# Feed-forward, attention, feed-forward on eight cores: W1's first half loaded ahead of the second sequence, and a new written-out order for every engine

## The chip, the cores and the metric

One Trainium2 chip, all 8 cores. Every core runs the same program on its own 4 of the 32 sequences, and no core talks to another. The metric is the device time in microseconds (us) of the slowest core.

## The reference

```python
def mole(x, W, b, A, Bm, Rw):                      # 3 experts of rank 8
    gates = softmax(x @ Rw)                        # per token, over the experts
    zg = einsum('bsd,edr->ebsr', x, A) * gates
    return x @ W + b + (1 / 8) * einsum('ebsr,erh->bsh', zg, Bm)
def ffn(x): return mole(relu(mole(x, W1, b1, A1, B1, R1)), W2, b2, A2, B2, R2)    # 128 -> 512 -> 128
def attention(x):                                  # 16 heads, features of 16, values of 8
    A = tril(phi(q) @ phi(k).T)                    # phi(q).phi(k) = 1 + s + s*s/2, s = q.k/4
    return ((A @ v) / rowsum(A)) @ Wo
x = x + 0.5 * ffn(layernorm(x))                    # x: (32, 256, 128), float32
x = x + attention(layernorm(x))
x = x + 0.5 * ffn(layernorm(x))
```

## The kernel before

A core holds its 4 sequences (0 to 3) of 256 tokens in SBUF for the whole run. Three stages follow each other per sequence: `ff1`, `att` and `ff2` (classes `FeedForward` and `Attention`, both on top of `Norm`). A product in near-float32 precision is made of three fp16 products: a value is split into a high part (copied to fp16 by ACT) and a low part (value minus high part, by DVE). So each result of TensorE (PE) is read twice, first by ACT, then by DVE.

What the names mean:

- `stats`, `mean_var`, `rstd`, `norm`: LayerNorm of a sequence. DVE makes the statistics (L82, L87, L90), POOL the power of -0.5 (L113, or L116 with the shift L119), DVE (L94) or ACT (L104) the normalised rows. `xT` transposes them on PE, `xT_hi` and `xT_lo` split them.
- `hidden_hi/lo(s, k)`, `adapters1(s, k)`: half k of the first layer of sequence s and its expert part; `z1`: the expert and gate columns. `logits`, `exps`, `gates` (DVE, ACT, DVE, L217 to L245) make the softmax gates, for up to two items at once (a "round"); `zsT` transposes the gated values (PE L325) for the adapters. `h_hi` (ACT L278) and `h_lo` (DVE L252) split the hidden layer. `second_hi/lo`, `adapters2`: the second layer; `residual` (DVE L257) or `y_out` with POOL's `residual` (L281, L293) adds it to x.
- `project_hi/lo(b, which)`: queries or keys; `qk_hi`, `qk_lo`, `hi_again` (ACT L483, DVE L436, ACT L486 or DVE L440) lay their parts side by side; `stack(b, which, half)` transposes those on PE (L562) and copies them out (L489 on ACT, L443 on DVE). `v`, `v_hi`, `v_full`, `v_lo`: the values.
- `scores(b, k)`: two heads' scores, `square(b, k)`: their polynomial, in one pass of ACT over 768 columns (L500), 32 in all; `mask` (POOL L518); `head_sums`, `sums`, `ytok`, `normalise`, `yT`, `output`: the rest of attention.

Nothing schedules at run time: each engine has its list of calls written out in its own block, with semaphore waits between them, and works through it strictly in that order. PSUM has 8 banks; tables (`"xT": [0, 3, 6, 3]` and so on) say which bank each result takes. SP issues all loads in one queue, in the order of its list. Before the first real matmul, and in some gaps after it, PE multiplies a tile of zeros (`warm_up`, L1390), whose result nobody reads. The head of DVE's list, around which the change moves things, is:

```python
dve.wait_ge(x_in[0], 16)
f1.stats(0)
dve.wait_ge(ff1.stats, 1)
f1.mean_var(0)
dve.wait_ge(ff1.rstd, 1)
f1.norm(0)
dve.wait_ge(x_in[1], 16)
f1.stats(1)
dve.wait_ge(w1_hi, 1)
low_part(m.w1l[:, 0:256], m.w1h[:, 0:256], first_in[:, ZW + 0:ZW + 256], WS, w1_made)
```

Of the kernel before, what the change touches and what calls it, by code (L numbers as in the profile page):

```python
# [53 lines left out]
class Norm:  # L54


    def __init__(self, nc, ctx, name, mem):
# [15 lines left out]
        self.xn_act = sem("xn_act")  # L73

# [35 lines left out]
    def gpsimd(self, e, ops):  # L110
# [12 lines left out]
        ops.rstd, ops.rstd_and_shift = rstd, rstd_and_shift  # L123
# [244 lines left out]
class Attention(Norm):  # L368


    def __init__(self, nc, ctx, name, mem, banks):
# [10 lines left out]
        self.hi_again_act = sem("hi_again_act")  # L382
        self.stack_ps = sem("stack_ps")
# [128 lines left out]
    def gpsimd(self, e):  # L512
# [8 lines left out]
        ops.mask = mask  # L521
# [96 lines left out]
def program(nc, x, first, stack1, second, stack2, attention, out):  # L618
    with ExitStack() as ctx:
# [5 lines left out]
        def sem(name):  # L625
            return ctx.enter_context(nc.semaphore(name))
# [19 lines left out]
            for w in (m.awh, m.awl))  # L646
# [55 lines left out]
        def _(sp):  # L702
# [26 lines left out]
        def _(pool):  # L729
# [73 lines left out]
            a.mask(1, 6)  # L803
            pool.wait_ge(att.squares, 16)
# [19 lines left out]
            pool.wait_ge(ff2.variance, 2)  # L824
            f2.rstd(1)
# [5 lines left out]
            a.mask(3, 2)  # L831
            pool.wait_ge(att.squares, 28)
# [10 lines left out]
            f2.rstd(2)  # L843
# [8 lines left out]
        def _(dve):  # L852
# [998 lines left out]
```

## Time and profile before

| | |
|---|---|
| time, median of 3 runs | 99.26 us (99.22 to 99.53) |
| the profiled execution's own time | 100.08 us |
| its span, first to last instruction of the slowest core (core 5) | 98.4 us |
| spans of the eight cores | 96.6 to 98.4 us |
| busy on core 5 | PE 87.3, DVE 76.5, ACT 66.5, POOL 35.7 us |

The profiled execution took 1.7 us more than its span, for what lies around the program. Times in the rows are us from the start of the span. A busy PE says that a matmul was in flight, not that PE was at its peak.

### The profile page before, as it was taken

The numbers are of one execution on the slowest core, as the hardware profiler recorded it, in microseconds if no ns is written. First come the engines' busy times: TensorE is split into PE (matmuls) and PEld (weight loads), VectorE is DVE, ScalarE is ACT, GpSimd is POOL, SyncE is SP. The second block draws the span as 40 slices with busy tenths as digits, with TensorE's granted clock in tenths as the row PEclk, the third lists the DMA queues.
The fourth block names the chain that finished last, engine by engine and source line by source line (L and its number), as shares of the span: only waits on it lengthen the run. The fifth ranks groups of instructions, "written<-read, shape, count | busy, mean of one in ns | idle before, by whom it ended". The sixth has DMA issues, their size and how long they took to land.

```text
span 98.4 us, 2776 instructions; the slowest of 8 cores (96.6 to 98.4 us)
## 1 busy us (share of the span) xinstructions
PE 87.3 (89%) x1117; PEld 64.9 (66%) x1117; DVE 76.5 (78%) x269; ACT 66.5 (68%) x130; POOL 35.7 (36%) x74
## 2 busy tenths in 40 slices
PE   4979839989989989899999999999999999999550
PEld 1336628977588775656688567666568997799420
DVE  4359989479959999996868426988978997986971
ACT  6943597522768799979989989899971423565230
POOL 4502370400402005787523773379950202000220
PEclk9999996699999999999999999999999999999998
DMA  2798000000000000000000000000000000000014
GB/s 62 111 280 260 1 3 7 0 0 0 0 0 13 0 0 0 7 0 0 0 7 0 0 7 0 0 10 0 0 7 0 0 7 0 0 0 0 7 54 160
DMA packets 1965, 2.46 MB, mean 25 GB/s; under 512 B 224, under 2 KB 1600, under 8 KB 1952
## 3 DMA queue, kind: packets, MB, share of 16 engines
q1 hardware_dynamic: 1952, 2.28, 8.2%
q8 instruction: 9, 0.15, 0.6%
q14 instruction: 4, 0.03, 0.1%
HBM read 1.76 MB, written 0.52 MB: 23 GB/s over the span
## 4 chain that ended last, share of the span: by engine, by line
PE 50%; DVE 30%; ACT 6%; DMA 5%; POOL 3%; issue 2%; SPq 1%
PE ps L528 26%; PE ps L302 14%; PE ps L562 6%; DMA first_in<-first 5%; DVE ff_hl L252 4%; DVE qk L436 2%; DVE att_bn L82 2%; DVE x_sb L257 2%; DVE ff_zs_sb L245 2%; PE ps L532 2%; DVE att_xn_sb L94 1%; PE ps L325 1%; PE ps L597 1%; DVE q_stack L443 1%; DVE k_stack L443 1%
## 5 line engine op out<-in xcount | busy, mean ns | idle before, releaser
L500 ACT ACTIVATE G<-ps 128x768 f32<-128x768 f32 x32 | 24.3, 823 | 1.1 <-PE ps L528 1.0
L518 POOL TENSOR_SCALAR_AFFINE_SELECT G<-G 128x512 f32<-128x512 f32 x32 | 20.2, 643 | 12.0 <-ACT G L500 11.5
L528 PE MATMUL ps<-G,vf 128*32 128x256 f32 (+1 forms) x256 | 12.9, 330 | 0.0
L278 ACT ACTIVATE ff_hh<-ps 128x512 f16<-128x512 f32 x16 | 8.9, 593 | 4.4 <-PE ps L302 4.3
L302 PE MATMUL ps<-w2h,ff_hh 128*128 128x155 f16 x64 | 11.3, 246 | 0.0
L252 DVE SCALAR_TENSOR_TENSOR ff_hl<-ps,ff_hh 128x512 f16<-128x512 f32 x16 | 10.5, 683 | 1.0 <-ACT ff_hh L278 0.9
L302 PE MATMUL ps<-w2l,ff_hh 128*128 128x155 f16 x64 | 11.2, 246 | 0.0
L528 PEld LDWEIGHTS ps<-G,vf 128*32 128x32 f32 x256 | 6.9, 109 | 4.6 <-issue 1.0
L562 PE MATMUL ps<-ident,qk 128*128 128x128 f16 x128 | 8.8, 220 | 0.3 <-ACT G L500 0.3
L293 POOL TENSOR_TENSOR x_sb<-x_sb,ff_y_sb 128x256 f32<-128x256 f32 x3 | 2.2, 723 | 19.0 <-ACT ff_y_sb L281 19.0
L528 PE MATMUL ps<-q_stack,k_stack 64*128 64x128 f16 (+1 forms) x128 | 8.7, 246 | 0.2
L302 PE MATMUL ps<-ff_xh,w1h 128*128 128x256 f16 x32 | 7.8, 273 | 0.8 <-DVE w1l L857 0.7
L562 PEld LDWEIGHTS ps<-ident,qk 128*128 128x128 f16 x128 | 7.4, 98 | 1.5 <-issue 0.8
L113 POOL TENSOR_TENSOR ff_rs<-ff_ve,neg_half 128x2 f32<-128x2 f32 x6 | 4.1, 695 | 10.7 <-DVE ff_ve L90 10.7
L272 ACT ACTIVATE ff_ex<-ff_lg 128x12 f32<-128x12 f32 (+1 forms) x9 | 1.9, 212 | 8.8 <-DVE ff_lg L221 8.6
L302 PE MATMUL ps<-ff_xh,w1l 128*128 128x256 f16 x32 | 7.8, 272 | 0.0
L1390 PE MATMUL ps<-warm 128*128 128x512 f16 (+1 forms) x21 | 6.7, 452 | 1.2 <-DVE warm L859 1.2
L302 PE MATMUL ps<-w2h,ff_hl 128*128 128x155 f16 x64 | 7.2, 238 | 0.0
L325 PE MATMUL ps<-ident,ff_zs_sb 128*96 128x128 f16 x32 | 4.0, 226 | 3.6 <-DVE ff_zs_sb L245 3.6
L302 PEld LDWEIGHTS ps<-w2h,ff_hh 128*128 128x128 f16 x64 | 6.7, 105 | 0.4 <-ACT ff_hh L278 0.2
L302 PEld LDWEIGHTS ps<-w2l,ff_hh 128*128 128x128 f16 x64 | 6.7, 105 | 0.1
L528 PEld LDWEIGHTS ps<-q_stack,k_stack 64*128 64x128 f16 x128 | 4.0, 94 | 3.9 <-issue 1.9
(130 smaller groups left out, 219.3 us busy)
## 6 DMA issues: line engine op xcount, KB each, us to landing
x_sb<-x SPq DMA_DIRECT2D x4, 128.0 KB, 3.5
out_x<-x_sb SPq DMA_DIRECT2D x4, 128.0 KB, 1.8
aw_in<-attention SPq DMA_DIRECT2D x1, 384.0 KB, 5.4
second_in<-second SPq DMA_DIRECT2D x1, 310.0 KB, 5.0
stack_in<-stack SPq DMA_DIRECT2D x1, 192.0 KB, 4.7
first_in<-first SPq DMA_DIRECT2D x1, 141.5 KB, 4.7
first_in<-first SPq DMA_DIRECT2D x1, 128.0 KB, 4.7
stack_in<-stack SPq DMA_DIRECT2D x1, 48.0 KB, 5.0
```

What stands on the lines that cost most here:

```text
L82: last = e.bn_stats(self.bn[:, s, t, :], self.x_tile(s, t))
L113: e.tensor_tensor(self.rs[:, s, :], self.ve[:, s, :], self.m.neg_half[:, :], ALU.pow).then_inc(self.rstd, 1)
L252: e.scalar_tensor_tensor(out=self.hl[:, s, cs, :], in0=self.hidden_bank(s, k), scalar=0.0, in1=self.hh[:, s, cs, :], op0=ALU.max, op1=ALU. ...
L278: e.activation(self.hh[:, s, 2 * k:2 * k + 2, :], self.hidden_bank(s, k), ACT.Relu).then_inc(self.h_hi, 1)
L293: e.tensor_tensor(xs, xs, self.y_sb[:, s, :], ALU.add).then_inc(self.done_pool, 1)
L302: return e.matmul(out, lhsT, rhs, start=start, stop=stop, skip_group_check=True)
L325: last = e.transpose(self.zsT_bank(layer, s)[:, t * P:(t + 1) * P], self.zs_sb[:, r, i, t, :, :].rearrange("p k c -> p (k c)"), m.ident16[ ...
L500: e.activation(m.G[:, k, :, 0:SW], self.score_banks(b, k), ACT.Square, bias=1.0, scale=0.25 / (WS * WS)).then_inc(self.squares, 1)
L518: e.affine_select(out=g, in_=g, compare_op=ALU.is_ge, fill=0.0, base=0, pattern=[[0, SP], [1, P]], channel_multiplier=-1).then_inc(self.ma ...
L528: return e.matmul(out, lhsT, rhs, start=start, stop=stop, skip_group_check=True, **kw)
L562: last = e.transpose(self.stack_bank(b, which, half)[:, n, t * P:(t + 1) * P], rows, m.ident16[:, :])
L1390: pe.matmul(m.ps[:, 7, 0:columns], warm[:, 0:P], warm[:, 0:columns], start=True, stop=True, skip_group_check=True)
```

## The change

SP issues the first half of W1 (with the gate and expert columns; 141.5 KB) second, and x of sequence 1 third; before, these two stood the other way round. Everything else of the change is order, place and bank: the lists of PE, DVE, ACT and POOL are rewritten from the first statistics to the last residual, the tables of banks too. Some pieces change their engine: on ACT now and no longer on DVE are `hi_again(1, 0)` and `(3, 1)`, four stack copies, `f2.norm(2)` and five zsT copies; on DVE and no longer on ACT are `a.norm(0)`, three `v_full`, two `sums`, three stack copies and three zsT copies; `f1.residual(1)` and `(2)` go over ACT and POOL, `(3)` over DVE. Two functions for POOL are defined and never called. In ff1 `zsT` and `adapters2` of sequences 2 and 3 are issued amid the scores of attention. The dummy matmuls: 13 of 512 columns at the start as before, then 12 of 256 columns where there were 8; four of them now lie in the second layer of ff1.

```diff
             load_x(0)
+            sp.dma_start(first_in[:, 0:ZW + HID // 2], first[:, 0:ZW + HID // 2]).then_inc(first_there, 16)
             load_x(1)
-            sp.dma_start(first_in[:, 0:ZW + HID // 2], first[:, 0:ZW + HID // 2]).then_inc(first_there, 16)
...
             f1.mean_var(0)
+            dve.wait_ge(x_in[1], 16)
+            f1.stats(1)
+            dve.wait_ge(ff1.stats, 2)
+            f1.mean_var(1)
             dve.wait_ge(ff1.rstd, 1)
             f1.norm(0)
-            dve.wait_ge(x_in[1], 16)
-            f1.stats(1)
...
-                [2, 4, 6, 1, 1, 5, 5, 2],
+                [3, 0, 3, 0, 4, 0, 3, 3],
```

PE's list from the end of ff1's gates on, as it now stands (the last dummy matmuls, the entry into attention):

```python
f1.second_lo(2, 0)
warm_up(1, 4)
pe.wait_ge(att.xn, 1)
pe.wait_ge(ff1.y_read, 1)
a.xT(0)
pe.wait_ge(ff1.h_hi, 6)
f1.second_hi(2, 1)
pe.wait_ge(att.xT_hi, 1)
a.project_hi(0, 0)
```

**Place 1: DVE's list from the first statistics on.** `ff_bn`, `ff_mv`, `ff_ve` are LayerNorm's, `ff_xn_sb` the normalised rows, `w1l` and `b1s` low parts of weights, `ff_xl` the low part of a sequence's transposed rows. Before:

```order
L82 BN_STATS ff_bn<-x_sb 128x6 x2
L87 BN_AGGR ff_mv<-ff_bn 128x2 x2
L90 TENSOR_SCALAR ff_ve<-ff_mv 128x2
L94 TENSOR_SCALAR ff_xn_sb<-x_sb,ff_mv,ff_rs 128x128 x2
L82 BN_STATS ff_bn<-x_sb 128x6 x2
L857 SCALAR_TENSOR_TENSOR w1l<-first_in,w1h 128x256
L87 BN_AGGR ff_mv<-ff_bn 128x2 x2
L90 TENSOR_SCALAR ff_ve<-ff_mv 128x2
L212 TENSOR_TENSOR ff_xl<-ps,ff_xh 128x256
```

Now:

```order
L83 BN_STATS ff_bn<-x_sb 128x6 x2
L88 BN_AGGR ff_mv<-ff_bn 128x2 x2
L91 TENSOR_SCALAR ff_ve<-ff_mv 128x2
L83 BN_STATS ff_bn<-x_sb 128x6 x2
L88 BN_AGGR ff_mv<-ff_bn 128x2 x2
L91 TENSOR_SCALAR ff_ve<-ff_mv 128x2
L95 TENSOR_SCALAR ff_xn_sb<-x_sb,ff_mv,ff_rs 128x128 x2
L870 SCALAR_TENSOR_TENSOR w1l<-first_in,w1h 128x256
L95 TENSOR_SCALAR ff_xn_sb<-x_sb,ff_mv,ff_rs 128x128 x2
```

The statistics of sequence 1, which wait for its x, now stand ahead of the normalising of sequence 0.

**Place 2: DVE's list around the first gates** (`ff_mx`, `ff_lg` are `logits(0)`; from `ff_sm` on it is `gates(0)`). Before:

```order
L217 TENSOR_REDUCE ff_mx<-ps 128x4
L221 TENSOR_TENSOR ff_lg<-ps,ff_mx 128x12
L857 SCALAR_TENSOR_TENSOR b2s<-stack_in,row_scale,b2s 32x128
L230 TENSOR_REDUCE ff_sm<-ff_ex 128x4
L233 TENSOR_TENSOR ff_ze<-ps,ff_ex 128x48 x2
```

Now:

```order
L224 TENSOR_REDUCE ff_mx<-ps 128x4
L228 TENSOR_TENSOR ff_lg<-ps,ff_mx 128x12
L83 BN_STATS ff_bn<-x_sb 128x6 x2
L88 BN_AGGR ff_mv<-ff_bn 128x2 x2
L91 TENSOR_SCALAR ff_ve<-ff_mv 128x2
L83 BN_STATS ff_bn<-x_sb 128x6 x2
L237 TENSOR_REDUCE ff_sm<-ff_ex 128x4
L240 TENSOR_TENSOR ff_ze<-ps,ff_ex 128x48 x2
```

Statistics of sequences 2 and 3 now stand between the logits and the gates; `b1s` and `b2s` went behind the gates.

**Place 3: ACT's list up to the first squares** (`axh` is `a.xT_hi`, `qk<-ps` `qk_hi`, `qk<-qk` `hi_again`, `vh` and `vf` the values, `G` a square). Before, from `a.v_hi(0)` on:

```order
L493 ACTIVATE vh<-ps 128x32x8
L496 ACTIVATE vf<-ps 128x32x8
L483 ACTIVATE qk<-ps 128x2x16x16
L486 ACTIVATE qk<-qk 128x2x16x16
L483 ACTIVATE qk<-ps 128x2x16x16
L486 ACTIVATE qk<-qk 128x2x16x16
L480 ACTIVATE axh<-ps 128x256
L272 ACTIVATE ff_ex<-ff_lg 128x12
L493 ACTIVATE vh<-ps 128x32x8
L489 ACTIVATE q_stack<-ps 128x1024
L489 ACTIVATE k_stack<-ps 128x1024
L275 ACTIVATE ff_zsT<-ps 96x256
```

then `qk_hi(1, 0)`, `y_out(3)` and the first square. Now, from `a.xT_hi(0)` on:

```order
L488 ACTIVATE axh<-ps 128x256
L491 ACTIVATE qk<-ps 128x2x16x16
L494 ACTIVATE qk<-qk 128x2x16x16
L491 ACTIVATE qk<-ps 128x2x16x16
L494 ACTIVATE qk<-qk 128x2x16x16
L497 ACTIVATE q_stack<-ps 128x1024
L501 ACTIVATE vh<-ps 128x32x8
L497 ACTIVATE q_stack<-ps 128x1024
L508 ACTIVATE G<-ps 128x2x384
L488 ACTIVATE axh<-ps 128x256
L508 ACTIVATE G<-ps 128x2x384 x2
```

The first square now stands ahead of everything of sequence 1, and in front of ff1's last exponentials. On PE the same move shows in numbers: from `a.xT(0)` up to the first scores its list had 116 matmuls and now has 76; the 40 others (of ff1 and of sequence 1's attention) stand before `a.xT(0)` or, most of them, amid the scores. At the other end `f2.xT(0)` and `(1)`, two matmuls each, stood ahead of the last scores and now stand behind them.

## Rows read from the trace of the kernel before

**Rows 1.** The page: busy us (share of the span) and instructions, granted clock.

```profile
PE 87.3 (89%) x1117; PEld 64.9 (66%) x1117; DVE 76.5 (78%) x269; ACT 66.5 (68%) x130; POOL 35.7 (36%) x74
...
PEclk9999996699999999999999999999999999999998
```

**Rows 2.** All cores: span and mean granted clock.

```profile
core 4: 97.8 us, clock 0.985
core 5: 98.4 us, clock 0.978
```

**Rows 3.** Stretches of core 5: us, busy (x instructions) of PE, PEld, DVE, ACT, POOL, then PEclk.

```profile
11.87:14.47 2.60, 0.79 (x8) 0.41 (x7) 2.26 (x9) 1.93 (x5) 2.29 (x9) 1.00 0.01 3
15.24:18.90 3.66, 3.66 (x29) 3.42 (x28) 2.93 (x9) 2.21 (x5) 1.20 (x3) 0.54 0.02 4
```

**Rows 4.** Timeline of core 1: start, us, engine, line, what [idle before].

```profile
13.20 0.40 PE L325 MATMUL ps<-ident,ff_zs_sb 128*96 128x128 f16 x4 [1.30 <-DVE ff_zs_sb L245]
...
21.90 0.42 DVE L257 SCALAR_TENSOR_TENSOR x_sb<-ps,x_sb 128x256 f32<-128x256 f32 x1
```

**Rows 5.** Timeline of core 5 in ff1, three engines.

```profile
2.99 0.49 DVE L82 BATCH_NORM_STATS2 ff_bn<-x_sb 128x6 f32<-128x128 f32 x2 [0.87 <-DMA x_sb<-x]
4.86 0.60 DVE L94 TENSOR_SCALAR ff_xn_sb<-x_sb,ff_mv,ff_rs 128x128 f32<-128x128 f32 x2 [0.90 <-POOL ff_rs L113]
6.44 0.42 ACT L1156 ACTIVATE w1h<-first_in 128x256 f16<-128x256 f32 x1 [1.35 <-DMA first_in<-first]
6.89 0.42 DVE L857 SCALAR_TENSOR_TENSOR w1l<-first_in,w1h 128x256 f16<-128x256 f32 x1 [1.03 <-ACT w1h L1156]
...
9.19 0.74 DVE L857 SCALAR_TENSOR_TENSOR b1s<-stack_in,row_scale,b1s 32x512 f16<-32x512 f32 x1
...
11.09 0.17 DVE L217 TENSOR_REDUCE ff_mx<-ps 128x4 f32<-128x12 f32 x1
...
11.87 0.17 DVE L230 TENSOR_REDUCE ff_sm<-ff_ex 128x4 f32<-128x12 f32 x1
...
13.34 0.40 PE L325 MATMUL ps<-ident,ff_zs_sb 128*96 128x128 f16 x4 [1.30 <-DVE ff_zs_sb L245]
...
14.47 0.61 PE L302 MATMUL ps<-ff_zsT,b1s 96*128 96x256 f16 x4 [0.51 <-ACT ff_zsT L275]
...
23.13 0.42 DVE L257 SCALAR_TENSOR_TENSOR x_sb<-ps,x_sb 128x256 f32<-128x256 f32 x1
```

**Rows 6.** Timeline of core 4, ACT: the two halves of W1.

```profile
5.37 0.42 ACT L1156 ACTIVATE w1h<-first_in 128x256 f16<-128x256 f32 x1 [0.29 <-DMA first_in<-first]
...
8.05 0.42 ACT L1160 ACTIVATE w1h<-first_in 128x256 f16<-128x256 f32 x1 [0.75 <-DMA first_in<-first]
```

**Rows 7.** Timeline of core 5 from ff1's first residual to the first square.

```profile
24.79 0.71 POOL L116 TENSOR_TENSOR att_rs<-att_ve,neg_half 128x2 f32<-128x2 f32 x1 [6.30 <-DVE att_ve L90]
...
26.14 0.88 ACT L104 ACTIVATE att_xn_sb<-x_sb,att_nmr,att_rs 128x128 f32<-128x128 f32 x2 [0.56 <-POOL att_nmr L119]
...
27.33 0.44 PE L532 MATMUL ps<-ident,att_xn_sb 128*128 128x128 f32 x2 [0.26 <-ACT ff_zsT L275]
...
37.84 0.82 ACT L500 ACTIVATE G<-ps 128x768 f32<-128x768 f32 x1
```

**Rows 8.** Stretches of core 5, from the entry into attention on.

```profile
27.33:37.39 10.06, 9.45 (x116) 7.91 (x118) 8.85 (x32) 7.96 (x17) 0.70 (x1) 1.00 0.01 3
37.84:72.78 34.94, 34.30 (x555) 23.50 (x554) 27.05 (x74) 32.41 (x55) 22.85 (x36) 1.00 0.01 2
72.78:91.83 19.05, 18.85 (x250) 16.75 (x245) 16.28 (x67) 8.12 (x22) 2.01 (x3) 1.00 0.01 3
91.83:98.37 6.54, 1.73 (x16) 0.81 (x13) 3.67 (x15) 1.34 (x4) 1.44 (x2) 0.93 0.23 80
```

**Rows 9.** ACT's groups from 37.84 to 72.78: xcount, busy, mean ns.

```profile
L500 ACT ACTIVATE G<-ps 128x768 f32<-128x768 f32 x32 | 24.3, 823 | 1.1 <-PE ps L528 1.0
L483 ACT ACTIVATE qk<-ps 128x512 f16<-128x512 f32 x5 | 2.9, 610 | 0.0
L489 ACT ACTIVATE q_stack<-ps 128x1024 f16<-128x1024 f16 x2 | 2.1, 1054 | 0.0
L503 ACT ACTIVATE YT<-ps 128x256 f32<-128x256 f32 x3 | 1.2, 386 | 0.1
```

More of the change, by code:

```diff
@@ L882, in _ @@
[L882 to L889 removed]
+            dve.wait_ge(ff1.xT_hi, 2)
+            f1.xT_lo(1)
@@ L916, in _ @@
             f1.h_lo(1, 0)
+            dve.wait_ge(ff1.h_hi, 4)
+            f1.h_lo(1, 1)
+            low_part(m.b2s[LOW, :], m.b2s[LOW, :], stack2_in[LOW, :], row_scale[LOW, 1:2], b2_made)
             dve.wait_ge(ff1.z2_ps, 1)
             f1.logits(1)
+            dve.wait_ge(ff1.xT_hi, 4)
+            f1.xT_lo(3)
             dve.wait_ge(ff1.exps, 2)
             f1.gates(1)
-            f1.h_lo(1, 1)
-            dve.wait_ge(ff1.zsT_ps, 3)
-            f1.zsT(2, 0)
-            dve.wait_ge(ff1.xT_hi, 4)
-            f1.xT_lo(3)
+            dve.wait_ge(ff1.z2_ps, 2)
+            f1.logits(2)
+            dve.wait_ge(ff1.exps, 3)
+            f1.gates(2)
             dve.wait_ge(ff1.y_ps, 1)
@@ L963, in _ @@
             a.xT_lo(1)
[L964 to L974 removed]
+            dve.wait_ge(att.stack_ps, 4)
             a.stack(0, 1, 1)
@@ L1007, in _ @@
             a.qk_lo(2, 1)
-            a.hi_again(2, 0)
             a.hi_again(2, 1)
+            dve.wait_ge(att.v_hi, 2)
+            a.v_full(1)
+            dve.wait_ge(att.v_full, 2)
+            a.v_lo(1)
             dve.wait_ge(att.stack_ps, 9)
             a.stack(2, 0, 0)
-            dve.wait_ge(att.ytok_ps, 1)
-            a.normalise(0)
+            a.mean_var(3)
+            dve.wait_ge(att.stack_ps, 10)
+            a.stack(2, 0, 1)
+            dve.wait_ge(att.sums_ps, 6)
+            a.sums(1, 0)
@@ L1036, in _ @@
+            a.v_full(2)
+            a.hi_again(3, 0)
+            dve.wait_ge(att.v_full, 3)
+            a.v_lo(2)
+            dve.wait_ge(att.v_hi, 4)
+            a.v_full(3)
+            dve.wait_ge(att.v_full, 4)
+            a.v_lo(3)
+            dve.wait_ge(att.qk_hi, 8)
+            a.qk_lo(3, 1)
+            a.residual(0)
+            dve.wait_ge(att.sums_ps, 10)
+            a.sums(2, 0)
+            dve.wait_ge(att.done, 1)
+            f2.stats(0)
             dve.wait_ge(att.stack_ps, 14)
@@ L1047, in _ @@
-            dve.wait_ge(att.stack_ps, 15)
-            a.stack(3, 1, 0)
+            dve.wait_ge(ff2.rstd, 1)
+            f2.norm(0)
+            dve.wait_ge(att.sums_ps, 12)
+            a.sums(2, 1)
             dve.wait_ge(att.out_ps, 2)
@@ new lines, in _ @@
+            f1.zsT(2, 2)
+            pe.wait_ge(att.sums, 1)
+            a.stack(1, 0, 0)
+            pe.wait_ge(att.squares, 6)
+            a.stack(1, 0, 1)
+            pe.wait_ge(ff1.zsT_act, 6)
+            f1.adapters2(2)
+            pe.wait_ge(att.hi_again, 1)
+            a.stack(1, 1, 0)
+            pe.wait_ge(att.squares, 7)
+            a.scores(0, 7)
+            pe.wait_ge(att.stack_dve, 3)
+            a.stack(1, 1, 1)
+            pe.wait_ge(att.masked, 6)
+            a.head_sums(0, 2)
```

919 lines of the change are left out of this document (443 added, 476 removed), and 6 rows, old and new, of the table att.

## The prediction

> **What bounds the kernel now.** I read the page first, then all cores, then core 5 stage by stage. The page calls PE busy 89% of the span, DVE 78%, ACT 68% [rows 1]; an average over stages does not say which wait ends last, so I cut the span where the first and the last square (the 32 ACT passes over the scores) lie.
>
> The clock row has one dip, two slices at 14.8 to 19.7 us [rows 1]. Close up, from 15.24 to 18.90 us the granted clock was 0.54, so mostly the 1.2 GHz level instead of 2.4. Ahead of it PE was busy 0.79 of 2.60 us, while the first gates were made [rows 3]. Core 1 had the same gap in front of its first `zsT` (1.30 us) and no dip: from that `zsT` to the first residual it took 8.70 us, core 5 took 9.79 [rows 4, 5]. So the dip cost core 5 about 1.1 us. Without it core 5 would span 97.3 us and core 4, at 97.8, would be last [rows 2]. The profiled execution took 100.08 us; 0.6 less is 99.5, and the timed runs have 99.26. I take it that most timed runs have no such dip on their last core, and count from 99.26.
>
> The stretch 37.84 to 72.78 holds all squares. PE is busy 34.30 of 34.94 us there, weight loads 23.50, DVE 27.05, ACT 32.41 [rows 8]. The squares alone are 24.3 us, and waited 1.1 us in all for PE [rows 9]. ACT has 2.5 us left in 35, and PE's busy time contains matmuls that only wait for a bank that ACT has not read. I take ACT as the bound of this stretch, PE as the next. Behind it come 19.05 us in which PE is busy 18.85, and a tail of 6.54 us, a chain of last gates, residuals and stores [rows 8].
>
> The Trainium skill, page "Perfetto Trace Analysis", section "Identifying the Most-Contended Engine", says the same of such a row: matmul busy share is a bad measure of PE's load, weight-load share a better one, and for ScalarE occupancy is fair. By that rule PE is at 67% and ACT at 93% here, and the sum would be the one below; by the busy row it would be the second rival.
>
> **The change, part by part.** It falls into four stretches. Where I chain instructions I use the durations of [rows 5, 7, 9] and some 0.05 us for each hand-over.
>
> *Head, to the first adapters.* x of sequence 1 now stands behind 141.5 KB of W1. On core 5 the first half of W1, third in the queue, was there at 6.4 us, on core 4 at 5.4 [rows 5, 6]. The same bytes are in front of x of sequence 1 now, so I expect it at these times; bounds are 4.9 (DVE took sequence 1's statistics up at 5.38 without a wait, so x was there then; 0.5 earlier is the best I allow) and 8.05, the latest landing of any of the first four loads (W1's second half on core 4) [rows 6]. I take 6.4 for a late core. DVE then has statistics (0.49, mean and variance 0.45), normalise 0.60, `w1l` 0.42, normalise 0.60, `arh`, `w1l`, `arl` 0.7, two `xT_lo` 0.7, and the logits come at 10.7 against 11.09 us before. But behind the logits stand three more pieces, 1.4 us in all, where only `b2s` and the exponentials (0.78 from logits to gates) stood. The gates end at 13.8 against 13.2, `zsT` follows at 13.9 against 13.34, and as `b1s` (0.74) comes next and ACT no longer does the attention weights first, the adapters start at 14.6 against 14.47 [rows 5]. Cost at that point: 0.1 us. On core 4, whose W1 second half landed at 8.05 [rows 6], the new order waits less: both normalises are done by then, which by the same chain puts its `zsT` at 13.3 instead of 13.6.
>
> *ff1, from the adapters to the attention's first transpose.* On ACT, attention's weights and `xT_hi(2)` now stand between the adapters and `h_hi(0, 0)`: it starts at 15.7 instead of 14.9. All four `h_lo` (0.6 each) and five pieces of gates and logits then stand ahead of `residual(0)` on DVE, and by the chain it begins at 24.2, against 22.0 on core 5 without its dip (23.13 less 1.1) [rows 5]. Most of that comes back: before, the way from it to `a.xT(0)` was 4.2 us, with POOL's 0.71 and shift and ACT's 0.88 in it [rows 7]; now DVE normalises and it is 2.7. So `a.xT(0)` comes at 26.9 against 26.2: **+0.7 us**. The four dummy matmuls (0.11 each) lie in waits here; if the waits are gone, they cost 0.4.
>
> *From `a.xT(0)` to the first scores.* 116 matmuls took 10.06 us [rows 8], 0.087 each with their waits. 76 remain, 6.6 us: **-3.5 us**. My hand chain gives 6.3, so the bounds are -3.8 and, if this stretch is bound by the copies and not by PE's list, -2.0.
>
> *The squares.* The 40 matmuls are now amid the scores; if ACT bounds this stretch, they lie in PE's slack. ACT's own list there gains a `qk_hi` (0.61), two `hi_again` (0.6 each, as `qk_hi`), a stack copy (1.05), and loses three small copies (0.33 net each) [rows 9]: **+1.8 us**, with the same 2.5 us of waits. Behind the last square stand now `f2.xT(0)` and `(1)` with their copies, about two fp32 transposes at 0.22 each: **+0.4 us**. The last 25 us keep their order nearly; I cost them at nothing, as PE is full there with the same work and the tail is the same chain. DVE gets some 3.3 us more in the stretch of the squares (gates and logits of the last ff1 round, `v_full`, `sums`, `v_lo(1)`, less two `hi_again` and two `xT_lo`): 30.4 of about 36 us, still less full than ACT.
>
> Sum: 0.7 - 3.5 + 1.8 + 0.4 = -0.6. 99.26 - 0.6 = **98.7 us**; against the profiled execution 100.08 - 0.6 for the dip - 0.6 = 98.9.
>
> **The rivals.**
>
> 1. *The clock falls in the head.* The first matmul on real data (`xT(0)`) can only follow `stats(1)`, `mean_var(1)` and `norm(0)`: 1.6 us after x of sequence 1, at 8.0 on a late core, while the dummies end near 5.9. From 5.9 until W1's low half is there at 9.4, PE has about 1 us of work in 3.5. The gap that went ahead of the dip was 0.79 in 2.60 [rows 3], so this one is emptier. Against: where x lands at 5.0 the gap is 2.2 us, and core 1 kept its clock over the same gap as core 5. Price: a dip as on core 5, 1.1 us, since half-speed matmuls would push the hidden layer behind the gates. It decides once one of the late cores dips. 98.7 + 1.1 = 99.8. The Trainium skill, "TensorE: Matmul & The Clock Gate", section "Why this matters for your kernels", warns of idle gaps between matmul bursts; by that rule the moved load speaks against the change.
>
> 2. *PE bounds the squares.* Then the 40 matmuls cost there what they save ahead, 40 x 0.087 = 3.5, in place of ACT's 1.8 us: 0.7 - 3.5 + 3.5 + 0.4 = +1.1 at most; with PE's own cost of them (stack transposes, 256-column products, some 0.07) 2.8: +0.4. Half of it hidden gives no change, 99.3.
>
> 3. *DVE becomes late.* It carries ff1's last gates between queries and keys of sequence 1. If each of four sequences waits 0.3 us for its low parts or stack copies, 1.2 us: 99.9.
>
> 4. *More is gained.* x of sequence 1 lands 0.5 us earlier than taken, or ff1's second layer has fewer waits: 98.2.
>
> **How the numbers follow.** Forecast 0.34, more gained 0.13, PE bound or all given back 0.22, clock 0.21, DVE 0.10. No change is within 0.3% (98.96 to 99.56), about what such a measurement can tell. Of the forecast and the fourth rival nearly all is faster: 0.45. Rival two and the edges make 0.23 the same, the other two 0.32 slower. Range 98.0 to 100.3; the forecast's own is 98.2 to 99.1.
>
> **What would show it.** Right: first square on an undisturbed core about 3 us earlier (33 to 34 us), last square about 1 us earlier, ACT over 90% busy between. The logits at about 4.3 us after x of sequence 1, the gates 1.8 us later. No clock dip at 15 to 19 us. Wrong: a dip at 8 to 12 us; x of sequence 1 there later than 6.5 us on the slowest core; ACT below 88% in the squares with waits for PE or for the stack copies of DVE; a longer stretch than 25.6 us behind the last square.

## The result, and the profile after

| | before | changed |
|---|---|---|
| median, same chip | 99.43 us (99.22 to 99.92, 10 runs) | 98.97 us (98.72 to 99.73, 10 runs) |
| ratio | | 0.9947, 95% interval 0.9927 to 0.9968 |
| profiled execution: own time, span | 100.08, 98.4 us | 99.06, 97.3 us |
| spans of the eight cores | 96.6 to 98.4 | 96.5 to 97.3 |

Predicted was 98.7 us, with 98.2 to 99.1 as the forecast's own range. The change is faster, by 0.46 us or half a per cent, and the interval leaves out 1. Left out of the ratios of this study are three executions that ran slow, 105.87 us of q_before, 105.17 of stats3_later and 100.21 of no_dummies. The page of the slowest core, now core 2, answers to [rows 1]:

```profile
PE 86.3 (89%) x1121; PEld 63.9 (66%) x1121; DVE 77.4 (79%) x268; ACT 68.2 (70%) x131; POOL 37.7 (39%) x75
...
PEclk9999999999999999999999999999999999999996
...
PE 47%; DVE 30%; ACT 8%; DMA 4%; POOL 4%; issue 2%; SPq 1%
```

The dip of [rows 1] is gone, on this core and on the seven others. The third row is the chain that ended last, by engine: nearly half of it is PE, ACT has 8%.

Now the stretches. First the kernel before on core 1, which had no dip: from the first `zsT` to `a.xT(0)`, from there to the first square, and from there to the start of the last (us, busy of PE, PEld, DVE, ACT, POOL with instructions, granted clock).

```profile
13.20:26.10 12.90, 11.28 (x127) 8.71 (x127) 11.15 (x40) 7.86 (x21) 3.35 (x9) 1.00 0.01 2
26.10:36.60 10.50, 9.88 (x122) 8.19 (x123) 9.29 (x32) 8.41 (x18) 0.70 (x1) 1.00 0.01 3
36.60:70.80 34.20, 33.56 (x534) 23.03 (x536) 26.63 (x73) 31.67 (x53) 22.86 (x36) 1.00 0.01 2
```

The same three, and the rest up to the end, in the changed kernel on core 2:

```profile
12.99:26.37 13.38, 12.14 (x137) 9.81 (x137) 12.40 (x42) 9.43 (x23) 4.77 (x11) 1.00 0.01 2
26.37:32.59 6.22, 6.22 (x83) 5.37 (x84) 5.78 (x16) 4.73 (x8) 0.70 (x1) 1.00 0.01 4
32.59:70.52 37.93, 35.85 (x564) 25.01 (x566) 30.80 (x89) 34.23 (x57) 21.91 (x35) 1.00 0.01 2
70.52:97.33 26.81, 21.61 (x288) 18.26 (x276) 20.00 (x81) 12.22 (x32) 5.35 (x9) 0.97 0.07 21
```

Read the three stretches as one. Before they are 57.60 us with PE busy 54.72, now 57.53 us with PE busy 54.21. The large move (a stretch shorter by 4.3 us, the next longer by 3.7) nearly cancels. So where did half a microsecond come from? In every run of this study the stages from the first `zsT` to the last square have a length of their own that hardly varies among the cores that kept their clock. I therefore cut all runs in the same way; each entry is the median over the eight cores of one profiled execution, in us. A square is dated by its start.

| kernel | start to first `zsT` | to `a.xT(0)` | to first square | to last square | to the end |
|---|---|---|---|---|---|
| before | 13.09 | 12.93 | 10.51 | 34.21 | 26.56 |
| changed | 12.30 | 13.39 | 6.22 | 37.93 | 26.87 |
| q_before | 12.94 | 12.91 | 10.50 | 34.20 | 26.46 |
| q_after | 11.86 | 13.39 | 6.22 | 37.93 | 26.69 |
| before_head | 11.42 | 13.76 | 10.50 | 34.20 | 26.52 |
| head_act | 11.83 | 13.76 | 10.50 | 34.20 | 26.60 |
| stats3_later | 11.59 | 13.84 | 6.22 | 37.93 | 26.88 |
| no_dummies | 11.90 | 13.39 | 6.22 | 37.93 | 26.78 |
| no_four | 12.12 | 13.40 | 6.22 | 37.93 | 26.82 |
| x1_fourth | 14.45 | 13.38 | 6.22 | 37.93 | 26.71 |
| act_more | 12.50 | 13.39 | 6.22 | 38.15 | 26.83 |
| pe_more | 12.43 | 13.39 | 6.22 | 40.11 | 26.73 |
| before_act_more | 13.18 | 12.90 | 10.50 | 35.54 | 26.56 |
| before_pe_more | 13.26 | 12.91 | 10.50 | 36.65 | 26.48 |

From the first `zsT` to the end the kernel before needs 84.2 us (sum of its row) and the changed one 84.4. The gain lies ahead of the first `zsT` (0.8 us), and in the clock dip that is no longer there. When the loads land varies among cores and executions, and perhaps among chips: no_four has the head of q_after, but 12.12 in place of 11.86, on another chip. So times are compared by the ratio to the kernel before on the same chip, and small differences in the first column are not read.

### The profile page after: what moved, and what is told of

It reads as the page before. It is cut to its first block, busy times and chain, and to the rows that moved or that the text cites. A ratio compares the mean times of both kernels' runs of the same rounds, so it can differ in the third digit from the quotient of the medians.

```text
span 97.3 us, 2788 instructions; the slowest of 8 cores (96.5 to 97.3 us)
## 1 busy us (share of the span) xinstructions
PE 86.3 (89%) x1121; PEld 63.9 (66%) x1121; DVE 77.4 (79%) x268; ACT 68.2 (70%) x131; POOL 37.7 (39%) x75
## 4 chain that ended last, share of the span: by engine, by line
PE 47%; DVE 30%; ACT 8%; DMA 4%; POOL 4%; issue 2%; SPq 1%
PE ps L539 22%; PE ps L309 15%; ACT G L508 5%; DMA x_sb<-x 4%; DVE ff_hl L259 4%; PE ps L573 4%; DVE ff_xn_sb L95 3%; DVE att_xn_sb L95 2%; DVE ff_zs_sb L252 2%; PE ps L313 2%; PE ps L543 2%; DVE ff_zg L248 2%; DVE ff_zs_sb L249 2%; POOL att_rs L114 1%; PE ps L332 1%
## 5 line engine op out<-in xcount | busy, mean ns | idle before, releaser
L526 POOL TENSOR_SCALAR_AFFINE_SELECT G<-G 128x512 f32<-128x512 f32 x32 | 20.3, 640 | 17.8 <-ACT G L508 16.6
L309 PE MATMUL ps<-w2h,ff_hh 128*128 128x155 f16 x64 | 10.2, 232 | 0.0
L309 PE MATMUL ps<-w2l,ff_hh 128*128 128x155 f16 x64 | 10.2, 231 | 0.0
L1403 PE MATMUL ps<-warm 128*128 128x512 f16 (+1 forms) x25 | 8.7, 459 | 1.2 <-DVE warm L872 1.2
L300 POOL TENSOR_TENSOR x_sb<-x_sb,ff_y_sb 128x256 f32<-128x256 f32 x4 | 2.9, 724 | 11.1 <-ACT ff_y_sb L288 11.1
L114 POOL TENSOR_TENSOR ff_rs<-ff_ve,neg_half 128x2 f32<-128x2 f32 x5 | 3.5, 703 | 9.2 <-DVE ff_ve L91 9.2
L114 POOL TENSOR_TENSOR att_rs<-att_ve,neg_half 128x2 f32<-128x2 f32 x4 | 2.8, 701 | 10.4 <-DVE att_ve L91 10.4
L309 PEld LDWEIGHTS ps<-w2h,ff_hh 128*128 128x128 f16 x64 | 6.2, 97 | 0.4 <-DVE ff_hl L259 0.2
L444 DVE TENSOR_TENSOR qk<-ps,qk 128x512 f16<-128x512 f32 x8 | 5.4, 685 | 1.3 <-ACT qk L491 1.3
L309 PEld LDWEIGHTS ps<-w2l,ff_hh 128*128 128x128 f16 x64 | 6.2, 97 | 0.1
## 6 DMA issues: line engine op xcount, KB each, us to landing
first_in<-first SPq DMA_DIRECT2D x1, 141.5 KB, 2.2
```

The source lines that it names most:

```text
L114: e.tensor_tensor(self.rs[:, s, :], self.ve[:, s, :], self.m.neg_half[:, :], ALU.pow).then_inc(self.rstd, 1)
L300: e.tensor_tensor(xs, xs, self.y_sb[:, s, :], ALU.add).then_inc(self.done_pool, 1)
L309: return e.matmul(out, lhsT, rhs, start=start, stop=stop, skip_group_check=True)
L444: e.tensor_tensor(m.qk[:, :, which, :, 1 + which, :], self.qk_bank(b, which), m.qk[:, :, which, :, 0, :], ALU.subtract).then_inc(self.qk_l ...
L526: e.affine_select(out=g, in_=g, compare_op=ALU.is_ge, fill=0.0, base=0, pattern=[[0, SP], [1, P]], channel_multiplier=-1).then_inc(self.ma ...
L1403: pe.matmul(m.ps[:, bank, 0:columns], warm[:, 0:P], warm[:, 0:columns], start=True, stop=True, skip_group_check=True)
```

## The experiments

### The order of the loads, alone and undone

q_before is the kernel before with the new order of loads, and nothing else:

```diff
             load_x(0)
-            load_x(1)
             sp.dma_start(first_in[:, 0:ZW + HID // 2], ...).then_inc(first_there, 16)
+            load_x(1)
```

> The kernel before with the changed order of loads and nothing else. In the trace of the changed kernel x of sequence 1, now third, was there at 5.0 to 5.8 us on the eight cores (mean 5.3); before, the first half of W1, then third, at 5.0 to 6.4 (mean 5.7). Theory 'the queue gives the gain' (x of sequence 1 may come third, as nothing waits for it before W1's halves do, and W1 comes earlier): 0.4 to 0.8 us faster than before, about 98.8, as good as the whole change; logits at an earlier time than before on every core. Rival 'the new order gives the gain' (the four terms -0.6 and the queue worth nothing): within 0.2 us of before. A third, 'the old list of DVE wants x of sequence 1 early': DVE stands at the statistics of sequence 1 only after normalising sequence 0, so it loses nothing here.

Measured: 99.76 us, ratio 0.9991 (0.9966 to 1.0017). No gain. W1's first half did land earlier, at 3.5 to 5.1 us on the eight cores against 5.0 to 6.4, but nothing was waiting for it alone: on core 3 its second half landed at 5.95 us and ACT took it up only at 7.14, behind `xT_hi(0)`, much as in the kernel before (7.08). ACT had waited 1.47 us for `xT(0)` on PE there, which hangs on x of sequence 0 (landed at 3.40 us, before at 2.96), and not on W1.

q_after is the changed kernel with the old order of loads (the two lines swapped back).

> The changed kernel with the old order of loads (x of sequence 1 second, first half of W1 third). Theory 'the queue gives the gain': W1's first half is the late one again, by up to 0.6 us on the last core, and what hangs on it (low half of W1, both transposes' low parts) follows: 0.4 us slower than the changed kernel, 99.3 to 99.4. Rival 'the new list of DVE waits for x of sequence 1, and would rather have it early': DVE's chain from W1's first half to the logits is 3.3 us against 4.1 from x of sequence 1, so it would be 0.3 to 0.6 us faster than the changed kernel, 98.4 to 98.7.

Measured: 98.29 us, ratio 0.986 (0.982 to 0.990), the fastest of all kernels here. The interval lies wholly below that of the changed kernel. The rival holds: DVE's new list asks for x of sequence 1 first. DVE in the changed kernel, core 2, from the statistics of sequence 1 on (start, length in us, and in brackets the idle time before and what ended it):

```profile
5.86 0.49 DVE L83 BATCH_NORM_STATS2 ff_bn<-x_sb 128x6 f32<-128x128 f32 x2 [2.04 <-DMA x_sb<-x]
...
6.74 0.59 DVE L95 TENSOR_SCALAR ff_xn_sb<-x_sb,ff_mv,ff_rs 128x128 f32<-128x128 f32 x2
...
9.96 0.17 DVE L224 TENSOR_REDUCE ff_mx<-ps 128x4 f32<-128x12 f32 x1 [0.31 <-PE ps L309]
```

and in q_after, core 0:

```profile
3.99 0.48 DVE L83 BATCH_NORM_STATS2 ff_bn<-x_sb 128x6 f32<-128x128 f32 x2
...
5.88 0.43 DVE L870 SCALAR_TENSOR_TENSOR w1l<-first_in,w1h 128x256 f16<-128x256 f32 x1 [0.29 <-ACT w1h L1163]
...
8.53 0.17 DVE L224 TENSOR_REDUCE ff_mx<-ps 128x4 f32<-128x12 f32 x1 [0.31 <-PE ps L309]
```

In the first DVE stands idle for 2.04 us until x of sequence 1 is there, and then both normalisings, the statistics and the low parts follow in a row. In the second these statistics fill the time in which W1 is still on its way. (The two cores show the mechanism, not its size: core 2 is the latest of the eight. The median first `zsT` came 0.44 us earlier, 12.30 to 11.86.) So of the two halves of the head, the new order of the loads works against the new order of DVE. That W1's first half would come later again was true (it landed at 5.1 to 6.0 us on the eight cores, against 3.4 to 5.1), but the work that does not need it is done by then.

### The head alone, on the old rest

before_head takes the lists of DVE, ACT and PE of the changed kernel up to the first adapters, keeps the old loads, and leaves the rest as it was. The core of it:

```diff
+            dve.wait_ge(x_in[1], 16)
+            f1.stats(1)
+            dve.wait_ge(ff1.stats, 2)
+            f1.mean_var(1)
             dve.wait_ge(ff1.rstd, 1)
             f1.norm(0)
-            dve.wait_ge(x_in[1], 16)
-            f1.stats(1)
...
+            dve.wait_ge(x_in[2], 16)
+            f1.stats(2)
+            dve.wait_ge(ff1.stats, 3)
+            f1.mean_var(2)
             dve.wait_ge(ff1.exps, 1)
             f1.gates(0)
+            dve.wait_ge(b1_hi, 1)
+            low_part(m.b1s[LOW, :], ...)
+            dve.wait_ge(b2_hi, 1)
+            low_part(m.b2s[LOW, :], ...)
```

> The kernel before, loads in its own order, with the changed kernel's lists of DVE, ACT and PE from the first statistics up to the first adapters (as far as mean and variance of sequence 2; its statistics of sequence 3 stay where they were); from the adapters on everything is as before. In the runs so far the span behind the first zsT is 83.9 to 84.3 us on undisturbed cores of the kernel before and 84.2 to 84.5 on those of the changed one; all that differs is the time of that first zsT (12.3 to 13.6 before, 12.2 to 13.0 changed, 11.6 to 12.1 changed with the old loads). Theory 'the whole gain lies in the head, and the reordering of ff1's end and of attention is worth nothing': first zsT at 11.4 to 12.0, and the time 1.2 to 1.5 us under before, 98.2 to 98.5. Rival 'the reordering of attention carries a part of the gain': at most half of that, 99.0 or more. With a dip of the clock on some core ahead of the adapters, up to 1.1 us is given back.

Measured: 98.59 us, ratio 0.9923 (0.9898 to 0.9948): 0.8 to 1.0 us (by the ratio and by the medians) of q_after's 1.4, with the attention of before. The first `zsT` is 1.7 us earlier than before in the table, as expected, but 0.8 of it is given back at once (12.93 to 13.76). What I took for the cause stands on ACT between that `zsT` and its copy (core 0, first `zsT` at 11.42):

```profile
11.44 0.88 ACT L104 ACTIVATE ff_xn_sb<-x_sb,ff_nmr,ff_rs 128x128 f32<-128x128 f32 x2 [1.14 <-POOL ff_nmr L119]
12.23 0.83 ACT L1175 ACTIVATE awh<-aw_in 128x768 f16<-128x768 f32 x1
12.96 0.36 ACT L275 ACTIVATE ff_zsT<-ps 96x256 f16<-96x256 f16 x1
```

head_act moves the middle one ahead of the first:

```diff
+            act.wait_ge(att_there, 16)
+            act.activation(m.awh[:, :], aw_in[:, :], ACT.Copy, scale=WS).then_inc(aw_hi, 1)
             act.wait_ge(ff1.rstd, 3)
             f1.norm(2)
-            act.wait_ge(att_there, 16)
-            act.activation(m.awh[:, :], aw_in[:, :], ACT.Copy, scale=WS).then_inc(aw_hi, 1)
```

> The kernel before with the changed head (98.59 us, 0.9923 of before) and one more exchange on ACT: attention's weights (0.83 us) go ahead of the normalising of sequence 2, into a gap of 1.1 us, and no longer stand between the first zsT and its copy. In the head alone the way from the first zsT to the adapters was 1.95 us, in the changed kernel 1.14. From the adapters to the end both lists of ff1's rest and attention take 82.8 to 83.3 us. Theory 'the old rest and the new rest are worth the same, only the head counts': adapters 0.4 to 0.6 us earlier, time 98.0 to 98.2, not above the changed kernel with the old loads (98.29, ratio 0.986). Rival 'the new order of attention is worth the 0.3 us that lay between these two': it stays at 98.4 to 98.6.

Measured: 99.05 us, ratio 0.9919 (0.9888 to 0.9950) on a chip where the kernel before had 99.81, so the same as before_head and not the 0.986 of q_after. The adapters did start sooner (1.23 us behind the first `zsT`, core 0, against 1.96 in before_head), but the stage up to `a.xT(0)` is 13.76 us in both. My expectation counted one wait and not the one behind it, on DVE (head_act, core 0):

```profile
11.72 0.74 DVE L857 SCALAR_TENSOR_TENSOR b1s<-stack_in,row_scale,b1s 32x512 f16<-32x512 f32 x1
12.39 0.34 DVE L857 SCALAR_TENSOR_TENSOR b2s<-stack_in,row_scale,b2s 32x128 f16<-32x128 f32 x1
12.76 1.01 DVE L857 SCALAR_TENSOR_TENSOR w2l<-second_in,w2h 128x620 f16<-128x620 f32 x1
13.69 0.94 DVE L857 SCALAR_TENSOR_TENSOR awl<-aw_in,awh 128x768 f16<-128x768 f32 x1
14.55 0.41 DVE L212 TENSOR_TENSOR ff_xl<-ps,ff_xh 128x256 f16<-128x256 f32 x1
14.89 0.68 DVE L252 SCALAR_TENSOR_TENSOR ff_hl<-ps,ff_hh 128x512 f16<-128x512 f32 x1
```

DVE works without a pause until the first `h_lo` at 14.89, 3.06 us behind the first `zsT`, and the same 3.06 in before_head (11.42 to 14.48), whatever ACT does. So it seems that the pieces that the new head pushes behind the gates cost their time in the old list, while the new list of DVE (with `b2s` behind the four `h_lo`) loses less there, 13.39. No run moved these pieces by themselves. The theory "only the head counts" falls in part: 0.8 to 1.0 us is the head's, the other 0.4 to 0.6 needs the new lists behind it. By the ratios alone that is not certain, as the intervals of q_after (up to 0.990) and of the two heads (from 0.9888 and 0.9898) just overlap; the table bears it out. Of the new lists' part, 0.37 us lies between the first `zsT` and `a.xT(0)` (13.76 to 13.39), and 0.55 between `a.xT(0)` and the last square (44.70 to 44.15, with hardly any scatter). Behind the last square 0.1 to 0.2 us is given back, less than what that stage varies by from core to core.

stats3_later starts from q_after and shifts the other piece:

```diff
-            dve.wait_ge(x_in[3], 16)
-            f1.stats(3)
             dve.wait_ge(ff1.exps, 1)
             f1.gates(0)
...
             f1.zsT(1, 1)
+            dve.wait_ge(x_in[3], 16)
+            f1.stats(3)
+            dve.wait_ge(ff1.stats, 4)
             f1.mean_var(3)
```

> The changed kernel with the old order of loads, and on DVE the statistics of sequence 3 moved from between the first logits and the first gates to behind the zsT copy of sequence 1. They take 0.49 us there, in a chain that goes straight to the adapters. Theory 'what ends the chain to the first adapters counts in full up to the end, nothing behind absorbs it': first zsT 0.3 to 0.45 us earlier and the time 0.3 to 0.45 less, 97.85 to 98.0. Rival 'PE's list behind the adapters has slack that takes it up, or the third sequence's transposes come late': within 0.15 us of 98.29.

Measured: 98.44 us, ratio 0.989 (0.9866 to 0.9914), which does not differ from q_after's by their intervals, so the rival holds. The first `zsT` was 0.27 us earlier (11.86 to 11.59), the next stage 0.45 longer (13.39 to 13.84). Again DVE looks like the chain: a piece taken from ahead of the gates comes up behind them.

### What the squares are bound by

The prediction took ACT as the bound between the first and the last square. Two kernels test it on the changed kernel, two on the one before. The first adds copies that nobody reads, behind four of the squares; 0.62 to 0.69 us each in the trace.

```diff
             a.square(0, 7)
+            act.activation(spare[:, :], warm[:, :], ACT.Copy)
```

The second adds dummy matmuls, three each ahead of eight score products, into the bank that these then overwrite:

```diff
             pe.wait_ge(att.squares, 2)
+            filler(0, 3, 3)
             a.scores(0, 3)
```

> The changed kernel with four more copies of 128x512 fp16 on ACT amid the squares, nobody reads them; the like took 0.6 us each, 2.4 us in all. Theory 'ACT bounds the stretch of the squares': +2.0 to +2.4 us on that stretch and on the time (101.1 to 101.4). Rival 'PE bounds it, ACT follows': ACT's idle 3.7 us there takes most of it up, +0.3 to +1.0 (99.3 to 100.0).

> The changed kernel with 24 more dummy matmuls of 256 columns on PE amid the scores (three each ahead of eight of the score products, into the bank that these are about to fill); at 0.11 us each 2.6 us of PE. Theory 'ACT bounds the stretch of the squares and the 40 matmuls moved there cost only ACT's part': +0.3 to +1.0 us (99.3 to 100.0), the rest goes into PE's waits for banks. Rival 'PE bounds it': +2.2 to +2.6 us (101.2 to 101.6).

Measured: act_more 99.09 us, ratio 0.9944 (0.9914 to 0.9973), the changed kernel's own. The squares' stage grew by 0.22 us for 2.6 us of work. pe_more 101.18 us, ratio 1.0154 (1.0105 to 1.0203); the stage grew by 2.18 us, 0.09 for each of the 24 dummies, which follow each other at 0.11 us in the trace. The row of act_more (core 2) and that of pe_more (core 3):

```profile
32.70:70.85 38.15, 36.61 (x564) 25.09 (x566) 30.34 (x89) 35.77 (x60) 21.88 (x35) 1.00 0.01 2
```

```profile
32.16:72.25 40.09, 38.97 (x588) 26.83 (x590) 31.52 (x89) 34.98 (x56) 22.15 (x35) 1.00 0.01 2
```

More work on ACT made ACT's column fuller (35.77 of 38.15, 94%) and hardly moved the end; more on PE moved 2.18 of 2.6 us through. PE's list is nearly always on the chain of the changed squares, and ACT, at 90%, is not the bound. But the 0.22 is not ACT's price either. By the starts of the squares on core 0, against the changed kernel, the first added copy made the next square 0.53 us late; between the ninth and the fourteenth square 0.97 us came back, and behind the second copy 0.48 was lost again. What came back is a wait of PE for DVE, 0.93 us. The two normalisings of sequence 2 for attention, core 2, in the changed kernel and in act_more:

```profile
43.57 1.34 DVE L95 TENSOR_SCALAR att_xn_sb<-x_sb,att_mv,att_rs 128x128 f32<-128x128 f32 x2 [0.23 <-POOL att_rs L114]
```

```profile
43.69 0.60 DVE L95 TENSOR_SCALAR att_xn_sb<-x_sb,att_mv,att_rs 128x128 f32<-128x128 f32 x2 [0.23 <-POOL att_rs L114]
```

In the changed kernel POOL's masks (L526, from 43.51 us on) ran beside both, and the two took 0.65 and 0.77 us; in act_more the added copy had pushed the masks back (to 44.14), and they took 0.35 and 0.34. So a part of ACT's price was hidden by a collision of DVE and POOL that happened to fall away. How much ACT alone would cost there stays open, at less than PE.

PE is not full either. These are its waits in the stage in the changed kernel, core 2 (what it waited for, us in total, times, longest); before, on core 1, it waited 0.6 us in all, of which 0.3 for ACT.

```profile
PE ps L543 <- DVE att_xn_sb L95: 0.9, 1, 0.9
PE ps L539 <- DVE YT L460: 0.7, 1, 0.7
PE ps L539 <- DVE qk L444: 0.3, 1, 0.3
```

Was it so before the change?

> The kernel before with four more copies of 128x512 fp16 on ACT behind the same four squares as in the run on the changed kernel, where 2.4 us of them cost 0.1 to 0.2. My prediction took ACT as the bound of the squares before the change: by that +2.0 to +2.4 us. Theory 'PE, already': +0 to +0.4. In between (both are near the bound before, and the change moved it to PE): about +1.

> The kernel before with 24 more dummy matmuls of 256 columns ahead of the same eight score products as in the run on the changed kernel, where they made the way from the first to the last square 2.17 us longer (37.93 to 40.10). In the kernel before it is 34.21 us, and four more copies on ACT made it 35.54, 1.33 of their 2.4 us. Theory 'before, ACT and PE bound the squares by turns, and each pays about a half': +0.8 to +1.4 us, 35.0 to 35.6, time about 100.6 to 101. Rival 'PE was full then as well' (my second rival in its pure form): +2.0 to +2.4, 36.2 to 36.6, as in the changed kernel. A third, ACT alone: +0 to +0.4.

Measured: before_act_more 101.08 us, ratio 1.0155 (1.0120 to 1.0189), the stage 1.33 us longer (34.21 to 35.54). before_pe_more 102.19 us, ratio 1.0214 (1.0160 to 1.0267), the stage 2.44 us longer, to 36.65; its time has a dip of core 2 on top, so I go by the stage. Its row on core 3:

```profile
35.91:72.56 36.65, 36.45 (x558) 24.68 (x560) 26.44 (x73) 32.42 (x53) 22.91 (x36) 1.00 0.01 2
```

So my guess of "by turns, each a half" was wrong as well: PE paid 0.10 us for each dummy, nearly all of its price, and ACT's copies paid a half. PE was full before the change too. ACT's extra work stood in its way at three of the four places: by the starts of the squares on core 0, against core 1 of the kernel before, the four copies left what follows 0.5, 0.5, 0 and 0.3 us later.

### The dummy matmuls and the clock

no_dummies is q_after without the 12 dummies of 256 columns, no_four is q_after without the four in the second layer.

```diff
             f1.hidden_hi(1, 0)
-            warm_up(1, 7)
             f1.hidden_lo(1, 0)
             f1.hidden_hi(0, 0)
-            warm_up(1, 7)
...
```

> The changed kernel with the old order of loads (98.29 us) and without its 12 dummy matmuls of 256 columns; the 13 of 512 columns at the start stay. Theory 'the denser head of the list, not the dummies, keeps the clock up': no core shows a dip, and without four dummies in the second layer the time is equal or up to 0.4 us less, 97.9 to 98.3. Rival 'the dummies keep the clock up': one or more of the cores show the granted clock near 0.5 over some 3 us between 8 and 19 us, and the slowest is 1.0 us or more later, 99.3 or more.

> The changed kernel with the old order of loads, without the four dummy matmuls in the second layer of ff1; the eight in the head stay. Without all twelve the median was 99.13, with dips of the clock on single cores at 14 to 19 us. Theory 'it is the eight in the head that keep the clock up': no dip ahead of 20 us, 98.0 to 98.3, as the four cost nothing or their 0.4 us. Rival 'the four count too': a dip on one or more cores behind 18 us, 98.8 or more.

Measured: no_dummies 99.13 us, ratio 0.9951 (0.9915 to 0.9988), against 0.986 with them; its runs scatter from 98.31 to 100.21. no_four 98.69 us, ratio 0.9889 (0.9853 to 0.9926), no dip on any core, and the same 13.4 us from the first `zsT` to `a.xT(0)`. So the four cost nothing, or too little to be seen.

That the eight in the head save their 0.8 us through the clock, as the rival has it, does not follow. The spans of the cores did not grow: the longest span of an execution is 96.5 us in the median of no_dummies (100.21 us left out) and 96.55 in q_after. What grew is the time outside the spans. In 134 executions of the kernel before, the changed kernel and the eleven other variants, the time exceeds the longest span by 1.67 to 1.86 us, in seven of the ten of no_dummies by 2.5 to 3.1. Why is open; the traces begin and end with the spans.

A dip did come. In the profiled execution of no_dummies (100.21 us) core 7 had one, with 14.74 us from the first `zsT` to `a.xT(0)` in place of 13.39:

```profile
11.00:13.00 2.00, 0.69 (x7) 0.51 (x8) 1.87 (x7) 1.22 (x4) 1.59 (x5) 1.00 0.02 4
13.00:15.00 2.00, 2.00 (x16) 1.47 (x15) 1.97 (x5) 2.00 (x5) 1.54 (x2) 0.79 0.00 0
15.00:17.00 2.00, 2.00 (x16) 1.82 (x15) 2.00 (x4) 1.72 (x4) 1.08 (x5) 0.50 0.03 8
```

PE was busy 0.69 of the 2 us around the gates, then the granted clock went to 0.50, the 1.2 GHz level. But cores 3 and 6 of the same execution were busy 0.64 and 0.62 there and kept 1.00, so such a gap goes ahead of a dip without always bringing one. Nor was core 7 (97.2 us) the slowest: core 3 was, at 97.7 us, without a dip in its head. No core dipped ahead of the tail in the profiles of q_after, before_head, head_act, stats3_later and no_four, 40 in all, nor in the changed kernel and act_more, 16 more; in those of before, q_before, before_act_more and before_pe_more, 6 of 32 did, all between 14 and 19 us. One dip in eight cores without the dummies against none in eight with them (q_after) is too few to show what they do.

x1_fourth puts x of sequence 1 behind both halves of W1 in the changed kernel:

```diff
-            load_x(1)
             sp.dma_start(first_in[:, ZW + HID // 2:], ...).then_inc(rest_there, 16)
+            load_x(1)
```

> The changed kernel with x of sequence 1 fourth, behind both halves of W1. W1's second half was there at 6.3 to 6.8 us when it stood fourth, so x of sequence 1 should be there at 5.9 to 7.0, against 5.0 to 5.8. My prediction has everything up to the end hang on that landing: 0.9 to 1.2 us later, 99.9 to 100.2. The first rival of the prediction (the clock falls in the gap ahead of the first real matmuls) adds up to 1 us where x of sequence 1 is there behind 6.5 us: then some cores show a granted clock near 0.5 between 9 and 14 us, and 100.5 or more. Rival 'the second half of W1, now a little earlier, gives half of it back': 99.5.

Measured: 100.91 us, ratio 1.0110 (1.0072 to 1.0149). Its statistics of sequence 1 started at 6.47 to 7.37 us. Seven of eight cores dipped; the one with 6.47 did not. (In pe_more, where the head is the changed kernel's, x of sequence 1 was latest on core 2, at 6.54 us; that core dipped too, from 9 to 13 us, and the seven others did not.) The gap of core 1 (7.37), in rows of one us:

```profile
7.00:8.00 1.00, 0.00 (x0) 0.00 (x0) 0.60 (x4) 0.00 (x0) 0.00 (x0) 1.00 0.93 302
8.00:9.00 1.00, 0.05 (x1) 0.09 (x2) 0.97 (x6) 0.00 (x0) 0.58 (x1) 0.73 0.97 300
9.00:10.00 1.00, 1.00 (x5) 0.65 (x6) 0.99 (x5) 0.36 (x1) 0.15 (x1) 0.50 0.71 263
```

That is the mechanism of my first rival, at the place where I put it. On core 2, without the dip, the span is 97.91 us, 91.44 behind the start of its statistics of sequence 1; in the changed kernel's core 2 it is 97.33 less 5.86, 91.47. The seven others are 0.3 to 0.6 us above that: a dip here costs less than the 1.1 us of the later one, perhaps as much of the slowed work stands beside DVE's chain. Most of the loss is the landing itself: the median start of these statistics went from 5.17 to 6.83 us, and the time rose by 1.6 us by the ratios, 1.9 by the medians.

## Why the prediction was right, and where not

The time came out within the forecast, 0.27 us above the number. The sum did not come out term by term: predicted were +0.7, -3.5, +1.8 and +0.4, and the medians of the table give -0.3, -4.3, +3.7 and +0.3. The misses cancel, and that they do is luck.

- **The head.** From x of sequence 1 I predicted the logits after 4.3 us, the first `zsT` after 7.5, the adapters after 8.2 and `a.xT(0)` after 20.5. On core 2 they came 4.1, 7.1, 8.3 and 20.5 us after 5.86. These chains, made from single instructions, hold within 0.4 us. What I had wrong was the anchor: I took 6.4 us, and it was there at 5.0 to 5.9. So `a.xT(0)` was not 0.7 us later than before but at the same time, 26.37 against 26.10 and 26.55 on cores 1 and 4. That is the fourth rival's condition (0.5 earlier than taken), and the gain. By the medians of the table `a.xT(0)` came 0.3 us earlier than before.
- **To the first scores.** Predicted -3.5 us, measured -4.3 (10.51 to 6.22). Before, PE was busy 9.88 us and idle 0.62; now it is busy for all of the 6.22. The term took the mean price of all 116 matmuls, 0.087 us, for the 40 that left; by the stretches they were worth 0.107 each.
- **The squares.** This is the step that failed, "if ACT bounds this stretch, they lie in PE's slack": +1.8 us predicted, +3.7 measured (34.21 to 37.93). There was no such slack: 24 added dummies, 2.6 us, cost 2.44 us before and 2.18 after. By the rows of cores 1 and 2, PE was busy 2.3 us longer (33.56 to 35.85) and idle 1.4 us longer (0.64 to 2.08). The first is the second rival (PE's own cost of the 40, which I put at 2.8). The second is the third, which I gave the least chance: nearly all of that idle time is waits for DVE, once each for `att_xn`, `YT` and a `qk`. That the total is near the 3.5 of the second rival's pure form is chance. Seen from ACT, my list was too short, +2.6 us of work (31.67 to 34.23) and not 1.8, as I had overlooked a second stack copy (1.05), and the waits that I held constant grew by 1.2 us.
- **Behind the squares.** Predicted +0.4, measured +0.3 in the table (26.56 to 26.87). The mark that I set for being wrong, over 25.6 us behind the end of the last square, was met: on core 2 it was 26.0 (71.33 to 97.33). It took no account of this term.
- **The clock.** No dip at 15 to 19 us and none at 8 to 12: right on all eight cores. The rival needed x of sequence 1 at 6.5 us or later; here it was earlier, and x1_fourth shows it happening. One run of the ten at 99.73 us had a core with the lower mean clock 0.975; I cannot show that it was this gap, as it has no trace.

What pointed the wrong way was how I read [rows 8] and [rows 9]. PE's busy share was 98%, ACT's 93%, and I argued that PE's contains waits for banks. The Trainium skill, page "Perfetto Trace Analysis", section "Identifying the Most-Contended Engine", advises to judge PE by the share of weight loads, 67% there, and calls occupancy fair for ScalarE. By that rule ACT was to be the most contended. The trace does not bear this out: added work cost 2.44 and 2.18 of 2.6 us on PE, 1.33 and 0.22 of 2.5 to 2.6 us on ACT, before and after, and the measurement decides. The other rule of the Trainium skill that I weighed, from page "TensorE: Matmul & The Clock Gate", section "Why this matters for your kernels", that gaps between bursts of matmuls lose speed, agrees with x1_fourth, where PE was busy 0.05 of 2 us on core 1 and the clock fell to 0.73 and then 0.50.

What the change brings is then: about 1.4 us from the new lists, of which 0.8 to 1.0 is the head's, and about 0.9 lost again by the load order that came with them. The version to keep is q_after. How much of the 1.4 is the missing dip and how much the earlier gates can be bounded from the spans. From the kernel before to q_after, on the same chip, the span of the middle core of an execution went from 97.3 to 96.1 us, the longest from 98.0 to 96.55 (medians over the executions). So about 1.2 us is there on a core that need not have dipped, and at most some 0.3 is left for dips and other scatter of the slowest core.

## What to carry to other kernels

To learn which engine bounds a stretch, add a known amount of idle work to each candidate and see what the stretch gives; the busy columns of this case named the wrong one to a reader who explained PE's away. Then look where each added piece shows in the trace: on ACT a part of the price was hidden by a collision elsewhere that it happened to undo. And when a run is slower, look first whether its cores are: those of no_dummies were not. Moving work between two stretches that the same engine fills moves the time with it, and the sum stays. An order of loads and the order of the list that waits for them are one decision: each of these two was worse or nothing with the wrong partner.

## What the hardware showed

- The stages between `a.xT(0)` and the last square repeat from core to core and chip to chip within 0.03 us (without added work, first to last square: 34.20 to 34.22 in the old list, 37.92 to 37.95 in the new). Much of the scatter of the time is that of the first loads (landing of the third between 5.0 and 6.4 us in the kernel before) and of clock dips; the stage behind the last square varies by 0.2 to 0.5 us among undisturbed cores.
- DVE's normalising of 128x128 fp32 values took 0.33 to 0.35 us with POOL idle, and 0.59 to 0.79 us where POOL's masks or its `residual` ran beside it for 0.59 us or more (before, changed kernel and act_more, three cores of each).
- The same gap ahead of the first `zsT` brings a dip on some cores and not on others (6 of 32 in the kernels with the old head). PE was busy 0.69 of 2 us on the core of no_dummies that dipped, 0.62 and 0.64 on two that did not.
- A clock dip has no fixed price. In ff1's second layer it made the way from the first `zsT` to `a.xT(0)` 1.1 us longer in the old list (14.0 against 12.9) and 1.35 in no_dummies (14.74 against 13.39); in the head of x1_fourth it cost 0.3 to 0.6 us.
